# Eight-core post-norm layer (linear-attention scan and gated feed-forward): chunk 0's row moments, a queue order and the scratch transfers rearranged

### Which function is being tuned?

```python
q, k, v = x @ Wq.T + bq, x @ Wk.T + bk, x @ Wv.T + bv      # x: (8, 4096, 1024), DS = 64
d = sigmoid(decay)
S_t = d[:, None] * S_{t-1} + v_t k_t^T                     # scan over 4096 tokens
o_t = S_t q_t
attn = x + o @ Wo.T + bo
x1 = layernorm(x + attn)                                   # that is, of 2*x + o @ Wo.T + bo
wg, wu, wd = w_gate / 127, w_up / 127, w_down / 127        # int32 weights, hidden size 3072
ffn = (silu(x1 @ wg.T) * (x1 @ wu.T)) @ wd.T
out = layernorm(x1 + ffn)
```

### Which lines change?

It has three parts.

1. In chunk 0, TensorE adds 2x to the banks of the output projection (a matmul with `idn2`, twice the identity), in places that held filler matmuls (`keep_busy`). The moments and the first layernorm read the bank directly. The tile order becomes 2, 0, 3, 1; one pair of transposed copies goes from ScalarE to VectorE; unit 0's sums go to GpSimd, unit 1's behind the first low parts; an activation brings ScalarE's Silu table in earlier.
2. At the end of each phase's gate/up blocks in chunk 0, GpSimd makes the last low parts of h (products 7 and 3) before it reloads buffers for stage 5. The loads of chunk 1's x move from the last gate/up blocks into the down rounds.
3. Each unit goes to scratch in two transfers. Blocks 0 and 1 go once the unit has landed, ahead of its sums, the other five after them. `SLOT_B` and the layout of the down weights are changed so that no sum overwrites block 0 or 1 there.

```diff
+            def x2_0(i, hh):
+                if hh == 0:
+                    e.wait_ge(d_x[XORD(0)[i]], 16)
...
+                e.matmul(PB[XB0[i] + hh][:, :], idn2[:, :], xhalf(0, XORD(0)[i], hh), start=True, stop=False)
...
-            keep_busy(4, 3)
+            x2_0(0, 0)
             scores(0)
-            keep_busy(4, 4)
+            x2_0(0, 1)
...
+            def res1_0(i):
+                s = XORD(0)[i]
+                e.wait_ge(p_pr, i + 1)
+                for hh in range(2):
+                    step(e.bn_stats(st6[:, s * 12 + hh * 6:s * 12 + hh * 6 + 6], PB[XB0[i] + hh][:, :]))
+                settle()
+                e.bn_aggr(mv1[:, 2 * s:2 * s + 2], st6[:, s * 12:s * 12 + 12]).then_inc(v_mv1, 1)
...
             for i in range(NSUB):
-                res1(0, i, 2 * i)
-            unit(0)
-            ln1(0, 2)
-            ln1(0, 3)
-            unit(1)
-            for hf, j in XSUM0[:4]:
-                x1_sum(0, hf, j)
+                res1_0(i)
+            ln1_0(2)
+            ln1_0(3)
+            x1_sum(0, 0, 0)
+            x1_sum(0, 0, 1)
+            y_copy0()
+            x1_sum(0, 1, 0)
+            x1_sum(0, 1, 1)
             x1_lo0(0, 6)
             x1_lo0(1, 6)
+            unit(1)
...
+            unit_sums(e, 0, ve_step, ve_settle, g_un)       # GpSimd
...
                             if c == 0 and k == 13:
-                                reload(ph * 8 + j)
+                                if j < 5:
+                                    reload(ph * 8 + j)
                                 lo(b, J, u, 5)
                                 lo(b, J, u, 6)
...
-                            if c == 0 and ph == 0 and n < NCH and g in (30, 32, 34, 36):
-                                load_x(1, (g - 30) // 2)
...
                                 for p in (7, 3):
                                     lo(bs[-1][0], bs[-1][1], bs[-1][2], p)
+                                reload(ph * 8 + 5)
+                            if c == 0 and ph == 0 and n < NCH and i in (4, 8):
+                                load_x(1, 2 * j + (i - 4) // 4)
...
-            def write_unit(U):
-                e.wait_ge(v_un, U + 1)
+            def write_unit(U, s0, s1):
+                if s0 == 0:
+                    e.wait_ge(d_u[U % NUB], 16 * (U // NUB + 1))
+                else:
+                    un_done(e, U)
...
+            def write(U):
+                if U + 1 < len(UNITS):
+                    write_unit(U + 1, 0, 2)
+                write_unit(U, 2, 7)
```

More of the change, by code:

```diff
@@ L38 @@
 SLOT_A = {1: 0, 2: 1, 3: 6, 4: 3, 5: 4, 6: 5, 7: 2}
-SLOT_B = {1: 0, 2: 2, 3: 3, 4: 6, 5: 4, 6: 5, 7: 1}
+SLOT_B = {1: 0, 2: 1, 3: 3, 4: 6, 5: 4, 6: 5, 7: 2}
 NJ = 6
@@ L71 @@
 NB0, ND0 = 12, 4 * 14
-XORD = lambda n: (2, 0, 3, 1) if n > 0 else (0, 1, 2, 3)
+XORD = lambda n: (2, 0, 3, 1) if n > 0 else (0, 2, 1, 3)
+XB0 = (2, 4, 0, 6)
 XT_AT = (1, 2, 4, 5)
-XHI0 = ((0, 2), (0, 1), (1, 2), (1, 1), (0, 6), (0, 5), (1, 6), (1, 5), (0, 7), (1, 7),
+XHI0 = ((0, 1), (0, 2), (1, 1), (1, 2), (0, 6), (0, 5), (1, 6), (1, 5), (0, 7), (1, 7),
         (0, 4), (1, 4), (0, 3), (1, 3))
-XLO0_G = ((0, 2), (0, 1), (1, 2), (1, 1), (0, 5), (0, 7), (0, 4), (0, 3), (1, 3))
+XLO0_G = ((0, 1), (0, 2), (1, 1), (1, 2), (0, 5), (0, 7), (0, 4), (0, 3), (1, 3))
 XLO0_V = ((0, 6), (1, 6), (1, 5), (1, 7), (1, 4))
 XSUM0 = ((0, 0), (0, 1), (1, 0), (1, 1), (0, 2), (1, 2), (0, 3), (1, 3))
+a_y0 = lambda n: 6 + (n - 1) * 8 if n > 0 else 0
 def build(T_core):
@@ L138, in build @@
         idn = sb("idn", [128, 128])
+        idn2 = sb("idn2", [128, 128])
         st6 = sb("st6", [128, NSUB * 12])
@@ L171, in build @@
             "set", "wl", "un", "qk", "kT", "at", "st", "ao", "r1", "mv1", "ap1")]
-        v_fill = sem("v_fill")
+        v_fill, v_yc, a_i2 = sem("v_fill"), sem("v_yc"), sem("a_i2")
         v_al, v_v, v_xl, v_rs2, a_sd = sem("v_al"), sem("v_v"), sem("v_xl"), sem("v_rs2"), sem("a_sd")
@@ L175, in build @@
             "y", "xc", "lo", "c", "h", "s", "dn", "mv2", "ap2", "own")]
-        g_xl, g_xc, g_lo, g_ve, g_rs1, g_rs2, g_wl = [
-            sem("g_" + n) for n in ("xl", "xc", "lo", "ve", "rs1", "rs2", "wl")]
+        g_xl, g_xc, g_lo, g_ve, g_rs1, g_rs2, g_wl, g_un = [
+            sem("g_" + n) for n in ("xl", "xc", "lo", "ve", "rs1", "rs2", "wl", "un")]
         block = es.enter_context(nc.Block())
@@ L279, in xlo_done, with un_done, unit_sums @@
                     e.wait_ge(v_xc, XLO0_V.index((h, p)) + 1)
+        def un_done(e, U):
+            if U == 0:
+                e.wait_ge(g_un, 1)
+            else:
+                e.wait_ge(v_un, U)
+        def unit_sums(e, U, step, settle, done):
+            e.wait_ge(d_u[U % NUB], 16 * (U // NUB + 1))
+            A = lambda i: wreg[:, UB(U) + i * 512:UB(U) + (i + 1) * 512]
+            if UNITS[U][0] == "gu":
+                step(e.tensor_tensor(A(4), A(2), A(3), ALU.add))
+                e.tensor_tensor(A(2), A(0), A(2), ALU.subtract)
+                settle()
+                step(e.tensor_tensor(A(5), A(4), A(0), ALU.subtract))
+                settle()
+                e.tensor_tensor(A(6), A(1), A(5), ALU.subtract).then_inc(done, 1)
+            else:
+                step(e.tensor_tensor(A(4), A(2), A(0), ALU.subtract))
+                e.tensor_tensor(A(2), A(3), A(2), ALU.subtract)
+                settle()
+                step(e.tensor_tensor(A(5), A(3), A(4), ALU.subtract))
+                settle()
+                e.tensor_tensor(A(6), A(1), A(5), ALU.subtract).then_inc(done, 1)
         def tensor_program(e):
@@ L290, in qkv @@
                     e.wait_ge(v_xl, kt // 2 + 1)
-                if kt == 0 and n > 0:
-                    e.wait_ge(a_y, n * 8)
+                if kt == 0 and n == 1:
+                    e.wait_ge(v_yc, 2)
+                elif kt == 0 and n > 1:
+                    e.wait_ge(a_y, a_y0(n))
                 w = slice(kt * 192, (kt + 1) * 192)
@@ L335, in scan_b, with proj0, proj @@
                 ins.then_inc(p_i2, 1)
[L337 to L341, removed]
+            def x2_0(i, hh):
+                if hh == 0:
+                    e.wait_ge(d_x[XORD(0)[i]], 16)
+                    if i == 0:
+                        e.wait_ge(a_i2, 1)
+                    if i == 2:
+                        e.wait_ge(v_set, 3)
+                    if i == 3:
+                        e.wait_ge(v_ao, 2)
+                e.matmul(PB[XB0[i] + hh][:, :], idn2[:, :], xhalf(0, XORD(0)[i], hh), start=True, stop=False)
+            def proj0(i):
+                if i < 2:
+                    e.wait_ge(a_aoh, 2 * i + 2)
+                    e.wait_ge(v_al, i + 1)
+                t = slice(XORD(0)[i] * 128, (XORD(0)[i] + 1) * 128)
+                for hh in range(2):
+                    w = slice(hh * 512, (hh + 1) * 512)
+                    e.matmul(PB[XB0[i] + hh][:, :], ao1[:, t], wo1[:, w], start=False, stop=False)
+                    ins = e.matmul(PB[XB0[i] + hh][:, :], ao2[:, t], wo2[:, w], start=False, stop=True)
+                ins.then_inc(p_pr, 1)
+            def proj(n, i):
+                if i == 0:
                     e.wait_ge(a_aoh, 2 * n + 4)
@@ L346, in proj, with x1t @@
                     w = slice(hh * 512, (hh + 1) * 512)
[L347 to L351, removed]
+                    if i > 0:
+                        e.wait_ge(v_r1, (n - 1) * 8 + 2 * i - 1 + hh)
+                    e.matmul(PB[6 + hh][:, :], ao1[:, t], wo1[:, w], start=True, stop=False)
+                    ins = e.matmul(PB[6 + hh][:, :], ao2[:, t], wo2[:, w], start=False, stop=True)
                 ins.then_inc(p_pr, 1)
-            def x1t(n, i, bank=6):
+            def x1t(n, i):
+                bank = 6 if n > 0 else XB0[i]
                 if n == 0:
@@ L363, in x1t @@
                 if n > 0 and i > 0:
-                    e.wait_ge(a_y, n * 8 + 2 * i)
+                    e.wait_ge(a_y, a_y0(n) + 2 * i)
                 for dc in range(ND):
@@ L430, in dn_step @@
                         if m == 2:
-                            e.wait_ge(v_un, U_DN(ph, kts[-1]) + 1)
+                            un_done(e, U_DN(ph, kts[-1]))
                     else:
@@ L480, in tensor_program @@
             e.wait_ge(d_idn, 16)
+            keep_busy(4, 4)
             trq(0)
@@ L492, in tensor_program @@
             scan_a(0)
-            keep_busy(4, 5)
+            x2_0(1, 0)
+            x2_0(1, 1)
             scan_b(0)
-            keep_busy(4, 7)
+            x2_0(2, 0)
+            x2_0(2, 1)
             e.wait_ge(g_wl, 1)
             e.wait_ge(v_wl, 3)
[L498 to L503, removed]
+            for i in range(3):
+                proj0(i)
+            x2_0(3, 0)
+            x2_0(3, 1)
+            proj0(3)
+            x1t(0, 0)
+            x1t(0, 1)
+            e.wait_ge(a_y, 2)
+            keep_busy(2, 4)
+            x1t(0, 2)
+            keep_busy(2, 4)
+            x1t(0, 3)
             for c in range(NCH):
@@ L565, in ln1_0 @@
```

(113 more changed lines are left out.)

6 lines of the change are left out of this document (3 added, 3 removed).

### Where does the old version spend its time?

How to read it: one execution, slowest core, us unless ns; L and a number is a source line. 1 busy time by engine, 2 the same in 40 slices (tenths; PEclk the granted TensorE clock), 3 DMA queues, 4 the chain that set the end, 5 groups by cost and what they waited for, 6 DMA issues and landing times.

```text
span 1997.5 us, 42046 instructions; the slowest of 8 cores (1985.2 to 1997.5 us)
## 1 busy us (share of the span) xinstructions
PE 1943.8 (97%) x14946; PEld 1457.4 (73%) x14946; DVE 1142.0 (57%) x1956; ACT 642.8 (32%) x1205; POOL 493.9 (25%) x520
## 2 busy tenths in 40 slices
PE   7797999999999999999999999999999999999998
PEld 4684775967769587785868868597786968778684
DVE  6876787545545455554655546545465545555245
ACT  3541343422333134331333313332233412334132
POOL 3452254300143011430133201431014301141010
PEclk8899999999999999999999999999999999999999
DMA  8498886753538344483544735375353753436333
GB/s 187 130 222 220 208 205 207 232 175 110 175 131 264 127 163 139 138 273 103 173 140 159 238 116 180 109 224 196 116 170 128 233 168 117 169 122 222 122 128 122
DMA packets 113698, 337.63 MB, mean 169 GB/s; under 512 B 9651, under 2 KB 41908, under 8 KB 113494
## 3 DMA queue, kind: packets, MB, share of 16 engines
q1 hardware_dynamic: 91542, 269.78, 41.1%
q0 software_dynamic: 13888, 50.47, 10.8%
q10 hardware_dynamic: 8064, 14.68, 2.5%
HBM read 303.97 MB, written 49.81 MB: 177 GB/s over the span
## 4 chain that ended last, share of the span: by engine, by line
PE 91%; DVE 3%; issue 2%; DMA 2%; ACT 1%; POOL 0%; DVEq 0%; SPq 0%; ACTq 0%; POOLq 0%
PE pb L412 56%; PE pb L458 28%; DMA wgu_s<-wreg 1%; PE pb L366 1%; PE pb L297 1%; PE pb L299 1%; PE pb L298 1%; PE pb L350 1%; PE pb L351 1%; DVE st L847 0%; DVE xt L843 0%; PE pb L315 0%; DMA ws<-xT 0%; PE pb L333 0%; PE pb L327 0%
## 5 line engine op out<-in xcount | busy, mean ns | idle before, releaser
L412 PE MATMUL pb<-x1H,wreg 128*128 128x256 f16 x5376 | 1183.8, 273 | 13.2 <-ACT ws L631 6.3
L412 PE MATMUL pb<-x1L,wreg 128*128 128x256 bf16 x5376 | 1183.8, 273 | 0.0
L412 PEld LDWEIGHTS pb<-x1H,wreg 128*128 128x128 f16 x5376 | 526.7, 98 | 84.5 <-issue 18.2
L412 PEld LDWEIGHTS pb<-x1L,wreg 128*128 128x128 f16 x5376 | 526.7, 98 | 65.2
L458 PE MATMUL pb<-wreg,hH 128*128 128x512 f16 x1344 | 510.5, 380 | 16.0 <-POOL hL L1244 8.5
L458 PE MATMUL pb<-wreg,hL 128*128 128x512 f16 x1344 | 510.2, 380 | 0.0
L1244 POOL TENSOR_TENSOR hL<-ws,hH 128x512 bf16<-128x512 f32 (+1 forms) x207 | 204.7, 999 | 980.5 <-ACT hH L647 980.4
L990 DVE SCALAR_TENSOR_TENSOR xt<-pb,xt 128x512 f32<-128x512 f32 x252 | 171.7, 688 | 271.4 <-PE pb L458 270.3
L647 ACT CAST hH<-ws 128x512 f16<-128x512 f32 (+1 forms) x375 | 210.7, 574 | 234.9 <-DVE ws L960 139.1
L458 PEld LDWEIGHTS pb<-wreg,hH 128*128 128x128 f16 x1344 | 131.7, 98 | 176.1 <-issue 26.1
L458 PEld LDWEIGHTS pb<-wreg,hL 128*128 128x128 bf16 x1344 | 131.7, 98 | 150.7 <-issue 1.0
(11 more groups left out here) (162 smaller groups left out, 1501.6 us busy)
## 6 DMA issues: line engine op xcount, KB each, us to landing
wreg<-wgu_s SPq DMA_DIRECT2D x294, 512.0 KB, 4.0
wreg<-wdn_s SPq DMA_DIRECT2D x98, 768.0 KB, 4.5
wgu_s<-wreg SPq DMA_DIRECT2D x24, 896.0 KB, 5.9
xt<-x POOLq DMA_DIRECT2D x32, 512.0 KB, 7.0
xs<-xT ACTq DMA_DIRECT2D x56, 256.0 KB, 6.9
out<-xt POOLq DMA_DIRECT2D x28, 512.0 KB, 7.1
wreg<-wguT POOLq DMA_DIRECT2D x24, 512.0 KB, 10.6
wdn_s<-wreg SPq DMA_DIRECT2D x12, 896.0 KB, 6.2
```

The source lines that it names most:

```text
L412: ins = e.matmul(bank[:, uu * 256:(uu + 1) * 256], wreg[:, wb[uu] + ku * 128:wb[uu] + ku * 128 + 128], xsrc[:, off:off + 256], start=(OPEN ...
```

### How long did it take before?

| what | us |
|---|---|
| three timed runs | 1999.25, 2339.93, 2360.97 (median 2339.93) |
| profiled execution, its own time | 1999.01 |
| span of its slowest core (core 7) | 1997.5 |
| spans of the eight cores | 1985.2 to 1997.5 |
| granted TensorE clock, mean by core | 0.989 to 0.995 |

### What was predicted before the run?

TensorE, at 97% of the span, was taken to bound the kernel, so only chunk 0's idle time could return: 1999 - 5 (front) - 8.5 (stall) = about 1985.5 us, in a range of 1975 to 1998 us.

### Did it help?

The edit saved 0.73% of the run time.

The changed kernel takes 1983.97 us (median of four runs, 1982.58 to 2008.29). Its ratio to the kernel before is 0.9927, with a 95% interval of 0.9898 to 0.9955: about 14.6 us of some 1998 us are gone. The ratio, and not the medians, is what to go by: two of the four runs of the kernel before fell into phases of a low granted clock (up to 2360.97 us), and its other two runs beside this one took 1997.08 and 1999.25 us.

A forecast was written before the change was run, and what follows sets the result against it.

The forecast's parts named there:

- the front: Chunk 0 up to the first full gate/up block: residual sums fall away (4 x 1.30 = 5.2 us); 4 to 6 us, 5 summed.
- the stall: First down round: TensorE's 8.5 us wait for GpSimd's low parts of h; 8.5 us gained in the sum.
- two smaller terms: Around the down rounds: a clock that holds after the wait, perhaps 2 us gained; new second-round waits, 2 us taken back.
- With the low parts first, nearly all of this wait goes: First down round: with GpSimd's low parts ahead of the reload, nearly all of TensorE's 8.5 us wait disappears.
- shorter in five parts of seven: Scratch write before the next round's buffers: shorter, but transfer engines nearly full, so 2 us of new second-down-round waits.
- The way to the other side: Chunk 0: x tiles and unit 0 land 10 us late, split writes delay down units 8.5 us; about 2004 us.

### Why the prediction came near in the sum, and where its terms were off

The forecast was 1985.5 us: 5 us less from the front (chunk 0's work up to its first gate/up product), and 8.5 us less from a stall at the first down round. Measured are 1983.97 us and a ratio of 0.9927, about 14.6 us. The direction, the two places and roughly the sum came out. The step that failed is the reading of one core's rows as the kernel's: it missed what made that core late, and it took that core's stall for the stall. In the medians of the eight cores the front gave 7.3 us and the stall 4.3 us; the first term was too small, the second too large, and that they nearly made up for each other is luck.

**The main cause.** TensorE reaches chunk 0's first gate/up product sooner, mainly because VectorE takes the moments straight from the bank (1.50 us a tile in place of 2.95 us), and at the first down round it no longer waits for GpSimd's low parts (8.5 us on the slowest core before). With the new front alone, the queue order, the x loads and the transfers as before, the kernel took 1991.37 us, ratio 0.9960: about 8.0 us. With only GpSimd's queue order changed in the kernel before, the ratio was 0.9966: about 6.8 us. Together these make 14.8 us beside the 14.6 us measured; each is known to 5 to 6 us either way. From the start of the second phase's gate/up products to the end, both kernels need about 1790.5 us.

**The front was sized at 4 to 6 us, which fits the five cores that were not late.** There the first down product starts 5.3 us earlier (149.9 to 144.6 us, means). What makes it up is a little other than argued. The argument counted the residual sums that fall away, 4 tiles of 1.30 us, 5.2 us. A tile's period on VectorE fell from 2.95 to 1.50 us, 5.8 us for four, and 1.5 us more went behind them, since the first layernorm now starts 0.2 us after the moments and not 1.7 us. From the start of the output projection to the first product for the next chunk, the time fell from 44.3 to 37.5 us in the median. But the projection itself starts later than it did on those five cores (34.2 to 37.4 us, before 32.5 to 34.9 us), which takes some of it back. Part of that is GpSimd's subtraction for wo, now held back by a wait: without that wait the projection starts at 33.2 to 34.8 us, though the first down product then comes no sooner (145.4 and 144.6 us, medians).

**The front's larger part on the slowest core was not seen.** The rows came from core 7, one of three late cores. There two VectorE operations took 2.31 and 2.02 us, where others took about 0.3 us, next to a GpSimd operation of 2.18 us, and the output projection began at 40.5 us. On these three cores the first down product now starts 11.0 us earlier, and the metric is the slowest core. The term of 5 us was short by 6 us where it counts. With that GpSimd operation held back in the kernel before, all cores began the projection at 33.7 to 36.1 us. What prevents the collision in the changed kernel is open: with its added wait taken out again no core was late either.

**The stall was sized at 8.5 us; it is 4.3 us on a median core.** The 8.5 us of waiting were those of the slowest core, for GpSimd's low parts of h; six others waited 3.0 to 5.6 us for the same low parts, and core 0 did not wait for them. From the first down product to the next gate/up product the kernel before took 47.1 us in the median and 51.4 us on core 7, the changed kernel 42.8 us. On core 7 alone the forecast fits (51.4 less 42.8 is 8.6 us). Its two smaller terms, 2 us more for the clock and 2 us back for new waits, were worked out from no rows, and both came out a little smaller. The granted clock from 140 to 200 us rose from 0.94 to 1.00 on the slowest cores, and TensorE's busy time in that stretch fell by 1.5 us (41.2 to 39.7 us). New waits took 1.4 us back, for the sums of a down unit, but in the first down round and not in the second. For core 7 that is 8.5 and 1.5 less 1.4, or 8.6 us.

**"With the low parts first, nearly all of this wait goes" was right of that edit alone, and not what the changed kernel hangs on.** With the order put back and the rest kept, no core waited for the low parts, and 1985.97 us (ratio 0.9921) can't be told from the changed kernel. With the x loads put back as well, seven cores waited 3.4 to 7.3 us again, at 1992.18 us. So the stall is removed twice over: by the order, and by moving 2 MB of x loads out of the scratch write's way, the split transfer (each unit to scratch in two parts) being in place. That the write is shorter in five parts of seven, as the prediction also said, did nothing by itself: with the split transfer alone of these three edits the stretch was 49.8 us, and with none of them 50.0 us.

**The way to the other side did not open.** The prediction feared that TensorE would wait for the x tiles and GpSimd for unit 0. TensorE's first matmul with x (24.86 us on core 3) did not wait for its tile. GpSimd waited 3.6 us for unit 0 there, but had its sums done at 36.95 us, ahead of the first moments at about 40 us.

**What the two gains do to each other.** With the new front alone, the stretch from the first down product to the next gate/up product grew from 47.1 to 50.0 us in the median: TensorE came 6.8 us earlier, and GpSimd's load behind the scratch write only 2.0 us. A forecast that adds a gain ahead of a wait on a transfer to the time behind it must ask what the transfer will do.

### What carries over to other kernels?

Where the metric is the slowest of many cores, read a wait on all of them before it becomes a term: here one wait was 8.5 us on the slowest core, 3.0 to 5.6 us on six and absent on one, and the slowest core was also one of three victims of a collision that the others escaped. In a queue that runs in order, put the work that others wait for ahead of an issue that has to wait for a landing; here that gave about 6.8 us alone (1 to 12 us inside its interval). A gain ahead of a transfer-bound wait is partly eaten by it (2.9 of 6.8 us here), so the two are worth making together.

### What did the runs show of the hardware?

A VectorE operation of 0.3 us can take 2.0 to 4.1 us beside GpSimd. In the kernel before and in the one with only the queue order changed, 9 of 16 cores had it, always at one or both of the same two operations (tensor_scalar and copy of 64x128 f32), while GpSimd issued four loads (2.14 us) and then subtracted (2.18 us). The core that had the longest one, 4.13 us, in the kernel with only the order changed (VectorE, then GpSimd):

```profile
21.09 4.13 DVE L1002 TENSOR_SCALAR xt<-xt,dsm 64x128 f32<-64x128 f32 x1
25.32 0.22 DVE L1079 COPY d0t<-xt 64x128 f32<-64x128 f32 x1
```

```profile
20.85 2.14 POOL L1189 DMA_DIRECT2D wreg<-wguT  x4
22.95 2.18 POOL L1266 TENSOR_TENSOR wo<-xt,wo 64x1024 bf16<-64x1024 f32 x1
```

It began 0.24 us after the loads' issue did and ended with the subtraction (25.22 and 25.13 us), so the time it lost covers the issues as well. What decides whether it happens is open, and the start times alone do not: in the kernel before, the tensor_scalar began 0.07 us ahead of the four issues on core 3 (19.31 and 19.38 us) and took 0.34 us, and 0.06 us ahead of them on core 7 (20.01 and 20.07 us) and took 2.31 us. Core 3, VectorE and GpSimd:

```profile
19.31 0.34 DVE L1002 TENSOR_SCALAR xt<-xt,dsm 64x128 f32<-64x128 f32 x1
```

```profile
19.38 2.13 POOL L1189 DMA_DIRECT2D wreg<-wguT  x4
21.48 2.18 POOL L1266 TENSOR_TENSOR wo<-xt,wo 64x1024 bf16<-64x1024 f32 x1
```

In the 48 cores' worth of the changed kernel, of four variants of it and of the kernel before with the wait added, neither operation took over 0.45 us. Tensor_tensor is not safe from it either: the 128x64 multiplication beside the same subtraction took 1.80 us, alone 0.23 us.

A scratch write of 896 KB took 26.66 us to land on core 7 before, with the transfer engines about full (their busy share was 1.04 from 140 to 168 us, as the profile counts it); the median of such writes was 5.9 us over the page of before.
